# Which operand of the expert up products stays in the array: slots or weights

**Profiler page.** The page is one execution under the profiler, slowest core; times in us unless marked ns, Lnnn a source line. Parts: engine busy times, 40 slices in busy tenths (PEclk is TensorE's granted clock), DMA queues, the critical chain, the costliest instruction groups (busy, mean ns, idle before and its releaser), DMA issues.

```text
span 151.1 us, 2755 instructions
## 1 busy us (share of the span) xinstructions
PE 142.5 (94%) x919; PEld 105.0 (69%) x919; DVE 112.8 (75%) x394; ACT 64.8 (43%) x172; POOL 48.6 (32%) x71
## 2 busy tenths in 40 slices
PE   7979899999998999999999999999999999999690
PEld 7946547958666677589888888865666665688580
DVE  2758999787998649869875993345877879578994
ACT  3125871277244542874995992023333431330000
POOL 7500003429913000000300004777778777400000
PEclk9999999999999999999999999999999999999999
DMA  3999999999999999700200300444443211169993
GB/s 102 303 381 380 416 415 381 356 349 348 348 351 351 350 348 349 241 4 0 79 0 0 117 4 20 106 112 120 118 113 69 82 63 51 61 188 373 390 325 114
DMA packets 22080, 31.28 MB, mean 207 GB/s; under 512 B 2065, under 2 KB 18231, under 8 KB 22066
## 3 DMA queue, kind: packets, MB, share of 16 engines
q1 hardware_dynamic: 20642, 27.71, 53.6%
q0 software_dynamic: 1424, 3.39, 8.3%
HBM read 23.65 MB, written 8.13 MB: 210 GB/s over the span
## 4 chain that ended last, share of the span: by engine, by line
PE 68%; DMA 10%; DVE 10%; issue 3%; SPq 3%; ACT 2%; POOL 1%; DVEq 0%; POOLq 0%
PE bank L1626 8%; PE bank L1435 7%; PE bank L1292 6%; PE score_pair L1292 6%; PE score_pair L1487 6%; PE score_pair L1413 5%; PE score_pair L1409 5%; DMA w_sb<-results 5%; PE bank L1487 4%; DMA w_sb<-in_L_wmod_dram 4%; PE bank L1648 3%; PE bank L1422 3%; PE score_pair L1610 2%; PE score_pair L1435 2%; PE score_pair L1698 2%
## 5 line engine op out<-in xcount | busy, mean ns | idle before, releaser
L497 POOL DMA_INDIRECT arena<-token_rows,gather_idx x16 | 16.0, 1002 | 10.3 <-DVE gather_idx L1037 5.8
L1626 PE MATMUL bank<-w_sb,arena 128*64 128x256 f32 x128 | 17.0, 387 | 0.0
L1435 PE MATMUL bank<-arena 128*128 128x256 f32 x56 | 13.7, 381 | 0.0
L470 POOL TENSOR_TENSOR base<-aT,mod 128x256 f32<-128x256 f32 x8 | 5.9, 733 | 23.9 <-DVE aT L850 19.2
L506 POOL DMA_INDIRECT results<-arena,res_idx x11 | 11.2, 1020 | 3.4 <-issue 2.7
L1626 PEld LDWEIGHTS bank<-w_sb,arena 128*64 128x64 f32 x128 | 8.4, 136 | 5.2 <-issue 2.1
L1435 PEld LDWEIGHTS bank<-arena 128*128 128x128 f32 x56 | 10.2, 191 | 1.8 <-issue 0.5
L590 ACT ACTIVATE prob<-score_pair,nmax 128x128 f32<-128x128 f32 (+7 forms) x8 | 5.9, 742 | 11.6 <-DVE nmax L921 11.6
L1413 PE MATMUL score_pair<-arena 128*128 128x512 f32 (+3 forms) x24 | 10.2, 505 | 0.0
L1409 PE MATMUL score_pair<-arena 128*128 128x512 f32 (+3 forms) x24 | 9.8, 490 | 0.0
L485 POOL DMA_INDIRECT first_row<-results,first_idx x1 | 1.2, 1246 | 23.6 <-DVE rows L947 23.6
(11 more groups left out here) (219 smaller groups left out, 334.4 us busy)
## 6 DMA issues: line engine op xcount, KB each, us to landing
w_sb<-in_L_ffn_w_dram SPq DMA_DIRECT2D x12, 1024.0 KB, 12.0
results<-prob SPq DMA_DIRECT2D x1, 4096.0 KB, 15.1
w_sb<-results SPq DMA_DIRECT2D x6, 512.0 KB, 7.4
token_rows<-rows SPq DMA_DIRECT2D x8, 144.0 KB
xin<-in_L_attn_x_dram SPq DMA_DIRECT2D x4, 256.0 KB, 6.4
w_sb<-in_L_wmod_dram SPq DMA_DIRECT2D x1, 1024.0 KB, 9.5
out_dram<-base SPq DMA_DIRECT2D x8, 128.0 KB, 2.3
w_sb<-in_L_attn_qkv_dram SPq DMA_DIRECT2D x1, 768.0 KB, 7.5
```

The costliest lines, as they stand in the source:

```text
L497: nc.gpsimd.indirect_dma_start(out=slot_in[:, r, :], out_offset=None, in_=rows_d, in_offset=bass.IndirectOffsetOnAxis(ap=gather_idx[:, r:r ...
L1435: last = t.matmul(PV_BANK[i][:, 0:H], probT[:, i % 2, j, :], vo[:, j, :], start=(j == 0), stop=(j == i))
L1626: last = t.matmul(bank[4 + g % 2][CAP * side:CAP * side + CAP, 2 * F * r:2 * F * r + 2 * F], slotT[:, k, CAP * e:CAP * e + CAP], w13_sb[:, ...
```

**Starting point.**

| what | value |
|---|---|
| median of three runs | 152.82 us |
| the profiled execution: its own time, its span | 152.88 us, 151.1 us |
| TensorE products busy | 142.5 us (94%), 919 records |
| VectorE, ScalarE, GpSimd busy | 112.8, 64.8, 48.6 us |
| granted clock of TensorE over the span | 1.0 |
| share of TensorE in the chain that ended last | 68% |

**Computes.**

```python
x = x + ga * attention(layernorm(x) * (1 + ca) + sa)
h = layernorm(x) * (1 + cb) + sb
# moe(h): buf[e, slot] = row of h; E = 32, CAP = 64, H = 256, F = 128
h_e = silu(einsum('ech,ehf->ecf', buf, w1)) * einsum('ech,ehf->ecf', buf, w3)   # up
ob = einsum('ecf,efh->ech', h_e, w2)                                           # down
y[token] = sum over its 4 experts of ob[expert, slot] * topk_w
x = x + gb * (y + shared_expert(h))
```

**Patch.** The up products swap operands: the 128x128 blocks of w1 and w3 are stationary and the 64 slots of an expert move, so the results have the 128 hidden features on the partitions. `turn_hid` and `hid_evac` are gone, and VectorE writes `hidT` directly. In the last groups the order of TensorE's program is also changed. Two smaller moves lie far ahead of the experts: the fold of the value and output weights (`fold_vo`) is issued in two halves with the transposes of the first rows between them, and one VectorE copy is placed inside `moments`.

```diff
         ob = [take(512) for _ in range(3)] + [aT[:, 0, 0:512]]
         silu_c = h2T[:, 0, 0:256].rearrange("p (k n) -> p k n", k=KT)
         gabs = h2T[:, 0, 512:1024].rearrange("p (m n) -> p m n", m=2)
-        act_h = h2T[:, 0, 0:512].rearrange("p (b r f) -> p b r f", b=2, r=2)
-        hid = h2T[:, 0, 512:1024].rearrange("p (b r f) -> p b r f", b=2, r=2)
-        hidT = prob[:, 1, 0:512].rearrange("p (b r s) -> p b r s", b=2, r=2)
+        act_h = h2T[:, 0, 0:512].rearrange("p (b e s) -> p b e s", b=2, e=4)
+        hidT = prob[:, 1, 0:512].rearrange("p (b e s) -> p b e s", b=2, e=4)
 
         back = xin[:, 0:4, :].rearrange("p a b -> p (a b)").bitcast(BF16).rearrange("p (r t q) -> p r t q", r=2, t=NT)
         first_parts = xin[:, 4:6, :].rearrange("p a b -> p (a b)").bitcast(BF16)\
...
         pos_bank = lambda b: bank[(0, 3, 7)[b]]
         POS, SLOTS = 128, (256, 256 + 2 * PAIRS)
         MOD_BANK = [bank[0], bank[2]]
+
+        up_bank = lambda g: bank[4 + g % 2][:, :].rearrange("p (e w s) -> p e w s", e=4, w=2)
 
         block = ctx.enter_context(nc.Block())
 
...
                 a.activation(slotT[:, 0, 256 * g:256 * g + 256], bank[0][:, 0:256], ACT.Identity,
                              bias=modc[:, 1, 0:1], scale=modc[:, 0, 0:1]).then_inc(slotT_act, 1)
 
-            def hid_evac(g):
-                act.wait_ge(hidT_mm, g + 1)
-                if g >= 2:
-                    act.wait_ge(down_mm, g - 1)
-                a.copy(hidT[:, g % 2], bank[2 + g % 2][:, 0:256].rearrange("p (r s) -> p r s", r=2))\
-                 .then_inc(hidT_done, 1)
-
             slot_evac(0)
             for g in range(EGROUPS):
-                if g >= 1:
-                    hid_evac(g - 1)
                 if g + 1 < EGROUPS:
                     slot_evac(g + 1)
                 act.wait_ge(up_mm, g + 1)
                 if g >= 2:
                     act.wait_ge(hid_done, g - 1)
-                a.activation(act_h[:, g % 2], bank[4 + g % 2][:, :].rearrange("p (r w f) -> p r w f", r=2, w=2)[:, :, 0, :],
-                             ACT.Silu).then_inc(silu_done, 1)
+                a.activation(act_h[:, g % 2], up_bank(g)[:, :, 0, :], ACT.Silu).then_inc(silu_done, 1)
             act.wait_ge(ob_done, BACK + 1)
             a.copy(first_parts[:, 0], first_back).then_inc(first_parted, 1)
-            hid_evac(EGROUPS - 1)
             act.wait_ge(first_rest, 1)
             a.copy(first_parts[:, 1], first_back).then_inc(first_parted, 1)
             act.wait_ge(ob_done, PAIRS)
...
             chain(v.tensor_tensor(cc[:, 1, :], cc[:, 0, :], cc[:, 3, :], ALU.mult))
             v.tensor_copy(silu_c[:, :, :], cc[:, 1, :].unsqueeze(2).to_broadcast([P, KT, P])).then_inc(silu_c_done, 1)
 
-            def moments(n, src):
+            def moments(n, src, between=None):
 
                 which, first, count = RSQRT[n]
                 tiles, mv = range(first, first + count), MOMENTS[which]
...
                     if which == 0:
                         dve.wait_ge(x_loaded[i // 2], 16)
                     step(v.bn_stats(st[:, i, :], src[:, i, :]))
+                if between:
+                    between()
                 settle()
                 for i in tiles:
                     last = v.bn_aggr(mv[:, i, :], st[:, i, :])
...
             shift(1, hstat_done)
             hn_tile(1)
             hn_tile(3)
-            moments(2, xin)
-            xn1_evac()
+            moments(2, xin, xn1_evac)
             shift(2, xstat_done)
             gates(0)
             wvo_evac()
...
 
                 dve.wait_ge(silu_done, g + 1)
                 if g >= 2:
-                    dve.wait_ge(hidT_mm, g - 1)
-                v.tensor_tensor(hid[:, g % 2], act_h[:, g % 2],
-                                bank[4 + g % 2][:, :].rearrange("p (r w f) -> p r w f", r=2, w=2)[:, :, 1, :],
-                                ALU.mult).then_inc(hid_done, 1)
+                    dve.wait_ge(down_mm, g - 1)
+                v.tensor_tensor(hidT[:, g % 2], act_h[:, g % 2], up_bank(g)[:, :, 1, :], ALU.mult).then_inc(hid_done, 1)
 
             def expert_evac(g):
 
...
                                    [(wT[:, 0, j, k, :], wT[:, 1, j].rearrange("p k q -> p (k q)")) for j in range(KT)])
                 last.then_inc(wqk_mm, 1)
 
-            def fold_vo():
-
-                pe.wait_ge(ring_drained, ring["wT2"] + 1)
-                pe.wait_ge(wo_loaded, 16)
-                for k in range(KT):
-                    last = product(bank[6][:, H * k:H * k + H], [(wT[:, 2, j, k, :], wo_sb[:, j, :])
-                                                                 for j in range(KT)])
-                last.then_inc(wvo_mm, 1)
+            def fold_vo(k):
+
+                if k == 0:
+                    pe.wait_ge(ring_drained, ring["wT2"] + 1)
+                    pe.wait_ge(wo_loaded, 16)
+                last = product(bank[6][:, H * k:H * k + H], [(wT[:, 2, j, k, :], wo_sb[:, j, :]) for j in range(KT)])
+                if k == KT - 1:
+                    last.then_inc(wvo_mm, 1)
 
             def turn_gate():
 
...
             fold_qk()
             pe.wait_ge(wmod_loaded[1], 16)
             mod_rows(1)
+            fold_vo(0)
             turn_h(0)
             turn_h(1)
-            fold_vo()
+            fold_vo(1)
             project_q(0)
             turn_gate()
             project_v(0)
...
                     pe.wait_ge(slotT_dve, g + 1)
                     if g >= 2:
                         pe.wait_ge(hid_done, g - 1)
-                for k in range(KT):
-                    for side in range(2):
-                        e = 4 * g + 2 * r + side
-                        last = t.matmul(bank[4 + g % 2][CAP * side:CAP * side + CAP, 2 * F * r:2 * F * r + 2 * F],
-                                        slotT[:, k, CAP * e:CAP * e + CAP], w13_sb[:, e, :, k, :],
-                                        start=(k == 0), stop=(k == KT - 1))
+                for e in (2 * r, 2 * r + 1):
+                    for what in range(2):
+                        slots = slice(CAP * (4 * g + e), CAP * (4 * g + e) + CAP)
+                        last = product(up_bank(g)[:, e, what, :], [(w13_sb[:, 4 * g + e, what, k, :], slotT[:, k, slots])
+                                                                   for k in range(KT)])
                 if r == 1:
                     last.then_inc(up_mm, 1)
 
-            def turn_hid(g):
+            def expert_down(g):
                 pe.wait_ge(hid_done, g + 1)
-                if g >= 2:
-                    pe.wait_ge(hidT_done, g - 1)
-                elif g == 0:
-                    pe.wait_ge(base_done, 2)
-                for r in range(2):
-                    last = t.transpose(bank[2 + g % 2][:, P * r:P * r + P], hid[:, g % 2, r, :], ident[:, :])
-                last.then_inc(hidT_mm, 1)
-
-            def expert_down(g):
-                pe.wait_ge(hidT_done, g + 1)
                 if g >= 2:
                     pe.wait_ge(ob_done, 2 * g - 2)
                 for r in range(2):
                     for side in range(2):
                         last = t.matmul(bank[6 + g % 2][CAP * side:CAP * side + CAP, H * r:H * r + H],
-                                        hidT[:, g % 2, r, CAP * side:CAP * side + CAP],
+                                        hidT[:, g % 2, 2 * r + side, :],
                                         w2_sb[:, 4 * g + 2 * r + side, :], start=True, stop=True)
                 last.then_inc(down_mm, 1)
 
...
             shared_down(1, (0,))
             for g in range(EGROUPS - 1):
                 expert_up(g, 0)
-                if g >= 1:
-                    turn_hid(g - 1)
                 turn_slots(g + 1)
                 expert_up(g, 1)
                 if g >= 1:
...
                 else:
                     shared_down(1, (1,))
             last_g = EGROUPS - 1
-            turn_hid(last_g - 1)
             expert_up(last_g, 0)
+            expert_up(last_g, 1)
             expert_down(last_g - 1)
-            expert_up(last_g, 1)
-            shared_down(3, (0,))
-            turn_hid(last_g)
-            shared_down(3, (1,))
+            shared_down(3)
             expert_down(last_g)
             shared_down(2)
 
...
             pe.wait_ge(back_first_done, NT)
             pe.wait_ge(back_done, NT)
             pe.wait_ge(first_rest, 2)
-            pe.wait_ge(hidT_done, EGROUPS)
+            pe.wait_ge(base_done, 2)
             for i in (0, 1, 3, 2, 6):
                 return_first(i)
             pe.wait_ge(ob_done, PAIRS)
```

More of the change, by code:

```diff
@@ L294, in adaln_attention_moe @@
         hid_done = sem("hid_done")
-        hidT_mm = sem("hidT_mm")
-        hidT_done = sem("hidT_done")
         back_done = sem("back_done")
```

**Predicted.** TensorE was taken to set the pace, with the end hanging on the last indirect store and reloads. Adding 10.5 and 2.5 us, less 2.6 and 0.9, gave +9.5; with a few tenths off for the fold, 162.5 us, between 158 and 168.

**Effect.** Change in run time: +7.2%.

| | before | after |
|---|---|---|
| median of ten runs | 152.95 us | 164.09 us |
| ratio | | 1.0722, 95% interval 1.0686 to 1.0759 |
| span of the profiled execution | 151.1 us | 162.7 us |
| TensorE products busy | 142.5 us, 919 records | 154.4 us, 1031 records |
| TensorE from the first up product to the first return product | 99.60 to 133.21: 33.6 us | 99.81 to 144.82: 45.0 us |

The change makes the kernel 7% slower. Of the 11.6 us between the spans, 11.4 come in the stretch of the last line, and 0.2 had come before it.

A forecast was written before the change was run, and what follows sets the result against it.

The forecast's parts named there:

- +9.5 us: At the end: 10.5 us for seven groups, 2.5 for group 7's up products, less 2.6 for transposes and 0.9 for stores.
- the few tenths that it gave the fold: Ahead of the experts: issuing the value and output weight fold in two halves saves a few tenths of a us.
- the load would set the pace: Up products: the 128x128 stationary load, about 107 ns, bounds each of 32 records; 3.4 us a group, 1.5 more.
- The size of a group: Expert groups on TensorE, 3.5 us each before: up products add 1.5 us, dropped transposes give back 0.37.
- The transposes' give-back: Transposes of hidden values on TensorE: removing them returns 0.37 us a group, 2.6 us for seven pairs.
- What sets the end: Kernel's end: hangs on group 6's down products, VectorE, the last indirect store at 129.07, its landing and 7.8 us reloads.
- the store of pair 12: Last indirect store, from group 6, at 129.07 before: delayed by seven longer groups and all of group 7's up products.
- The way to a time that is not slower: Up products: loads stream under neighbours, staying 1.7 us; about 151 us; chances 0.05 faster by over 2%, 0.06 within 2%.

**Why the prediction was right, and which of its steps missed.**

**The outcome.** The time rose from 152.95 to 164.09 us, ratio 1.0722 (1.0686 to 1.0759). The forecast was 162.5 us, between 158 and 168. Its own terms add up to 152.8 + 9.5 = 162.3, less the few tenths that it gave the fold.

**The main cause, rightly named.** The up products of a group of four experts went from 16 records of TensorE to 32, and from 1.87 to 3.66 us, because each record now has to load a full-width 128x128 block of weights in f32 and moves only 64 columns under it. The forecast said that the load would set the pace. Three runs, one execution each, show it, with effects far above the spread of some 2 us. With twice the moving columns under the same loads the kernel took 164.75 us and a record 0.112 instead of 0.108 us: the movement hides, the load doesn't. With each block loaded as two of 64 columns into the two halves of the array, the same 64 slots moving, the kernel took 151.95 us and a group's up products 2.01 us. And the kernel before, with both experts of a pair sent to the same half, took 166.7 us: its cheap up products came from the halves working together, which the full-width blocks give up. The Trainium skill, page "TensorE: Matmul & The Clock Gate", section "LDWEIGHTS (loading the stationary operand)", puts a load in ns at its columns divided by 1.2, by which 128 columns are an estimated 107. The 0.108 us from one record to the next here agree with it, though the profile gives a single load 192 ns. The Trainium skill, page "TensorEngine Tiling (Array Packing)", section "Key Properties", says that different tiles can load and multiply in parallel; the 0.029 us a record of the run with two half-width blocks agree.

**The size of a group, too small.** The forecast made a group 1.5 - 0.37 = 1.1 us longer; it got 1.57 us longer, 5.11 against 3.54. The up products were put at 3.4 us, 0.105 a record, between 0.10 of the nearest products in the kernel before (the gate logits, 128x128 f32 loads with 32 moving columns) and 0.107 from the lengths of loads. Measured were 3.66: 16 records at 0.108 are 1.73, and the first 16 of a group, behind half-width down products, take 1.93. The down products behind full-width ones take 1.01 instead of 0.86, a term that the forecast put at nothing. The Trainium skill, page "TensorEngine Tiling (Array Packing)", section "Key Properties", says that a change of tiling mode drains the engine; the 0.15 to 0.20 us at each change of form here agree.

**The transposes' give-back, mis-sized.** The forecast took 0.37 us a group off. With the transposes of the hidden values and their ScalarE copies alone left out of the kernel before, a group fell from 3.54 to 3.32 us, by 0.22: the rest of the 0.37 was the change from half-width to full-width products, which moved on to the slot transposes. The kernel after has as many such changes in a group as the kernel before, two, so that part was not given back. And that run as a whole did not get faster but slower, 156.21 against 153.44 us, since the stores and the reload behind them came no earlier, TensorE waited 4.42 us for the reload, and the granted clock fell to half.

**What sets the end, wrong for the kernel after.** The forecast followed the store of pair 12, the last to go through memory, and added to it the whole of the last group's up products, which the new order puts ahead. That store did come 11.86 us later, but it is not what ended last. With the old order of the last groups the store came 2.29 us earlier and the time stayed, 164.57 us, ratio 1.0748 (1.0686 to 1.0809). The end waited for TensorE's stream and then some 12 us of VectorE sums. In the kernel before the two paths were level: its chain ended over the store, but the same row of sums began at 136.78 there and at 148.38 after, 11.6 us apart like the spans, and with the fold alone changed the chain of that kernel ended over the sums. So the whole delay of TensorE's stream reached the end. Of the 11.4 us measured there, counting each piece from the end of the one ahead, the up products are 13.9 us (15.3 before, 29.2 after), the down products 1.0 more (7.1 to 8.1), the transposes 3.1 less, and the shared products, slot transposes and short waits together 0.4 less. That the forecast's +9.5 us came out near is in part luck: both paths carry the same up products, and they happened to be level before.

**The way to a time that is not slower.** It supposed that full-width f32 loads would stream at one column per cycle under their neighbours, and gave 151 us. They don't: 128 columns took 0.108 us at a granted clock of 1.00 (2.4 GHz), which is about half a column per cycle. A time of 151.95 us was reached, but by halving the width and loading the two halves side by side.

**The fold.** A few tenths were forecast. With the fold change alone the first expert product started 0.3 us earlier in the trace; the times, 152.88 against 153.69 us, ratio 0.998 (0.9944 to 1.0017), can't tell it from nothing.

**Left open.** Whether the kernel with the swap and two half-width blocks is faster than the kernel before isn't settled: it was run once. How much of the slower time without the transposes is the clock's isn't either, as no run has that wait at the full clock.

**What to carry to other kernels.**

When operands are swapped, count the records and price each at the longer of its stationary load and its movement: here a record with 128 f32 columns to load took 0.108 us with 64 columns moved, and 0.112 with 128. If the products before ran in two half-width tiles side by side, keep the halves after the swap; that alone was the difference between 164 us and the 152 us of one run. And before crediting removed work on a busy engine, look at the next wait: an engine at 94% busy gave nothing back when its transposes went, as a chain of stores and reloads stood just behind it.

**What the runs showed of the hardware that was not expected.**

- f32 loads into the two halves of the array overlap: 512 records with 64 columns to load and 64 to move were busy 17.9 us in all, 0.035 each, and 0.029 in the steady part.
- The kernel with less work was slower, and its trace shows the clock falling at the wait. With the transposes left out, TensorE did 0.51 us of work between 139 and 143 us of the span, and was granted 0.50 of its clock (1.2 GHz) from 143 to 147; its last products took about twice as long for part of the way, 3.78 us for 8 records instead of 1.99. The last 22 records took some 2.6 us more in all, and they started 1.5 us later, as the reload landed later. In the kernel before the wait at that place was 1.16 us and the clock stayed at 1.00 (2.4 GHz). The Trainium skill, page "TensorE: Matmul & The Clock Gate", section "What's actually happening", says that the throttled clock is the default and that activity releases it; this trace agrees, with 0.50 granted behind the wait, a mean of 0.73 from 147 to 151 us, where TensorE was busy throughout, and 1.00 after.
- A change between full-width and half-width products costs time at whichever products come next. The 0.37 us of two transposes between half-width products hold 0.15 us of it: with these transposes gone, the slot transposes behind them took 0.59 instead of 0.44 us.
